# Splitting three projections into fp32r halves, centring by a matrix, and rotating before the norm

**Profiler page.** One profiled execution on the slowest core, in us unless ns is written; L12 is line 12 of the kernel. 1 busy time (PEld: TensorE's weight loads), 2 busy tenths in 40 slices (PEclk: granted clock), 3 DMA queues, 4 the chain that ended last, 5 costly groups with the idle time before them and its releaser, 6 DMA issues.

```text
span 224.6 us, 5124 instructions; the slowest of 8 cores (220.8 to 224.6 us)
## 1 busy us (share of the span) xinstructions
PE 203.9 (91%) x1738; PEld 135.0 (60%) x1738; DVE 184.0 (82%) x370; ACT 172.0 (77%) x504; POOL 92.8 (41%) x73
## 2 busy tenths in 40 slices
PE   5796888957599999999999999999999999999992
PEld 5564545434267757655775576557756867776661
DVE  2648869998697888978999794999788996976784
ACT  4489978872847998499869897978788697987740
POOL 0010254516454134593563919941952676101100
PEclk9859999985659999999999999999999999999999
DMA  4999100220000020000200020011000200100001
GB/s 121 235 201 360 70 3 0 47 47 3 0 0 0 4 48 3 0 4 0 47 3 4 1 47 3 0 24 27 3 0 0 50 6 14 36 0 3 23 23 47
DMA packets 5274, 8.46 MB, mean 38 GB/s; under 512 B 1025, under 2 KB 2946, under 8 KB 5250
## 3 DMA queue, kind: packets, MB, share of 16 engines
q1 hardware_dynamic: 5106, 7.76, 13.0%
q10 hardware_dynamic: 144, 0.39, 0.5%
HBM read 5.53 MB, written 0.52 MB: 27 GB/s over the span
## 4 chain that ended last, share of the span: by engine, by line
PE 72%; DVE 9%; ACT 7%; issue 6%; DMA 2%; SPq 1%; DVEq 0%; ACTq 0%
PE ps L433 10%; PE ps L548 10%; PE ps L480 7%; PE ps L450 7%; PE ps L524 6%; PE ps L489 6%; PE ps L440 5%; PE ps L559 4%; PE ps L505 4%; PE ps L463 3%; DMA x_row<-in_x 2%; PE ps L509 2%; DVE ss L924 2%; PE ps L511 2%; PE ps L532 2%
## 5 line engine op out<-in xcount | busy, mean ns | idle before, releaser
L710 ACT ACTIVATE prob<-ps,nmax 128x128 f32<-128x128 f32 x128 | 45.1, 394 | 5.8 <-DVE nmax L965 5.8
L1154 POOL TENSOR_TENSOR qk_w<-qk_n,rot 128x512 f32<-128x512 f32 x20 | 31.1, 1580 | 21.2 <-DVE qk_n L950 21.0
L433 PE MATMUL ps<-wq,X 128*128 128x512 f32 x64 | 31.3, 626 | 3.5 <-DVE work L848 2.8
L710 ACT ACTIVATION_READ_ACCUMULATOR prob<-ps,nmax 128x1 f32 x128 | 29.9, 234 | 0.0
L1165 POOL TENSOR_TENSOR prob<-prob,lrec 128x1024 f32<-128x1024 f32 x8 | 18.8, 2349 | 21.5 <-DVE lrec L972 21.5
L548 PE MATMUL ps<-work,w1s 128*128 128x256 f32 (+1 forms) x96 | 24.1, 390 | 0.0
L965 DVE TENSOR_REDUCE nmax<-ps 128x8 f32<-128x1024 f32 x16 | 19.5, 1217 | 3.6 <-PE ps L480 3.6
L433 PEld LDWEIGHTS ps<-wq,X 128*128 128x128 f32 x64 | 12.2, 198 | 16.4 <-issue 10.7
L450 PE MATMUL ps<-idf,qk_u 128*128 128x128 f32 x128 | 19.4, 297 | 2.7 <-DVE qk_u L1009 1.8
L651 ACT ACTIVATE qk_sq<-ps 128x1024 f32<-128x1024 f32 x16 | 16.4, 1034 | 6.9 <-PE ps L433 6.8
L450 PEld LDWEIGHTS ps<-idf,qk_u 128*128 128x128 f32 x128 | 15.9, 152 | 8.4 <-issue 5.3
(11 more groups left out here) (129 smaller groups left out, 442.1 us busy)
## 6 DMA issues: line engine op xcount, KB each, us to landing
V<-V SPq DMA_DIRECT2D x16, 128.0 KB, 2.3
wq<-in_wqkv SPq DMA_DIRECT2D x2, 768.0 KB, 10.1
w1s<-in_w SPq DMA_DIRECT2D x2, 341.0 KB, 11.1
x_row<-in_x SPq DMA_DIRECT2D x4, 128.0 KB, 5.3
X<-in_xT SPq DMA_DIRECT2D x1, 512.0 KB, 7.0
wos<-in_wo SPq DMA_DIRECT2D x1, 512.0 KB, 10.1
outT<-X SPq DMA_DIRECT2D x4, 128.0 KB, 1.9
wmods<-in_wmod ACTq DMA_DIRECT2D x1, 384.0 KB, 3.7
```

The lines of the kernel that those rows point to most:

```text
L433: last = mm(ps[:, bank_of[f"q_proj{t}", u] + j, :], X[:, u % SEQS, TILE * t:TILE * t + TILE], wq[:, u // SEQS, INNER * j:INNER * j + INNER ...
L710: last = f(prob[:, t, h, :], ps[:, bank_of[f"s_mm{t}", u] + h // 4, o], ACT.Exp, bias=nmax[:, t, h:h + 1], accum_out=lsum[:, t, h:h + 1])
L1154: last = g.tensor_tensor(both(qk_w[:, t, :])[:, :, :, a], both(qk_n[:, t, :])[:, :, :, b], rot[:, u // SEQS, t, 2:4, a].unsqueeze(2).broad ...
```

**Old kernel.**

- time, median of 3 (range): 225.74 us (225.56 to 226.73)
- profiled execution: time / span of the slowest core: 226.41 us / 224.6 us
- spans of the 8 cores: 220.8 to 224.6 us
- busy: TensorE products (PE), 1738 records: 203.9 us (91%)
- busy: TensorE weight loads (PEld): 135.0 us (60%)
- busy: VectorE (DVE), 370 instructions: 184.0 us (82%)
- busy: ScalarE (ACT), 504 instructions: 172.0 us (77%)
- busy: GpSimd (POOL), 73 instructions: 92.8 us (41%)
- chain that ended last: PE 72%, DVE 9%, ACT 7%, issue 6%, DMA 2%

**Computes.**

```python
def _layer(x, wqkv, qs, ksc, wo, lg, lb, w1, b1, w2, b2):   # 8 heads of 64, window 64
    h = shift_token(x)                       # features 64..127 come from the token before
    q, k, v = jnp.split(h @ wqkv, 3, axis=-1)
    q = l2norm(q) * qs;  k = l2norm(k) * ksc
    q, k = rotary_xpos(q, k)
    o = local_attention(q, k, v)             # softmax over this window and the one before
    x = x + o @ wo
    h = shift_token(x)
    h = (h - h.mean(-1)) / jnp.sqrt(h.var(-1) + 1e-05) * lg + lb
    a, g = jnp.split(h @ w1 + b1, 2, axis=-1)
    return x + (a * jax.nn.gelu(g, approximate=False)) @ w2 + b2

def reference(x, ...):
    h = layernorm(x) * (1 + ca) + sa         # sa, ca, ga, sb, cb, gb from c
    x = x + ga * mixer(h)                    # tanh/sigmoid gates, a scan over tokens, a layernorm, + h
    h = layernorm(x) * (1 + cb) + sb
    return x + gb * ffn(h)                   # the two layers above
```

**Change tried.** The q, k, v projections and the MLP's first projection take both operands as a high part (a copy rounded to float32r) and a low part (what the rounding left), and sum three products per output in place of one fp32 product. Copies and subtractions that make the parts of the weights (once per layer) and of the activations (per unit) are added on ScalarE, VectorE and GpSimd. A matrix `centre` (identity minus 1/128) replaces the mean product, and the subtractions are gone. `ln_g` is multiplied into w1 and `ln_b @ w1` added to b1. The rotation reads the projections from PSUM ahead of the norm, and the norm's factor is multiplied in afterwards, for q and k apart. Some buffers get two copies, one gets fewer, and all four engine orders and bank lists are new.

```diff
             def q_proj(u, t):
                 take_bank(f"q_proj{t}", u)
-                layer_input(u)
+                pe.wait_ge(sig["h_lo"], u + 1)
+                pe.wait_ge(sig["wq_lo"], u // SEQS + 1)
+                l, p, tok = u // SEQS, u % 2, slice(TILE * t, TILE * t + TILE)
                 for j in range(2):
-                    last = mm(ps[:, bank_of[f"q_proj{t}", u] + j, :], X[:, u % SEQS, TILE * t:TILE * t + TILE],
-                              wq[:, u // SEQS, INNER * j:INNER * j + INNER], start=True, stop=True)
+                    o, dst = slice(INNER * j, INNER * j + INNER), ps[:, bank_of[f"q_proj{t}", u] + j, :]
+                    mm(dst, h_hi[:, p, tok], wq_lo[:, l, o], start=True, stop=False)
+                    mm(dst, h_lo[:, p, tok], wq_hi[:, l, o], start=False, stop=False)
+                    last = mm(dst, h_hi[:, p, tok], wq_hi[:, l, o], start=False, stop=True)
                 last.then_inc(sig[f"q_proj{t}"], 1)
...
             def c_up(u, k):
...
-                    last = mm(dst, w1s[:, l, o], crstd[:, b, :], start=True, stop=True)
+                    mm(dst, w1_lo[:, l, o], f_hi[:, p, :], start=True, stop=False)
+                    mm(dst, w1_hi[:, l, o], f_lo[:, p, :], start=False, stop=False)
+                    last = mm(dst, w1_hi[:, l, o], f_hi[:, p, :], start=False, stop=True)
...
             def c_mean(u):
...
-                mm(seq("c_mean", u), avg[:], X[:, u % SEQS, 0:L], start=True, stop=True).then_inc(sig["c_mean"], 1)
+                mm(seq("c_mean", u), centre[:], X[:, u % SEQS, 0:L], start=True, stop=True).then_inc(sig["c_mean"], 1)
...
+            def wq_high(l):
+                dve.wait_ge(sig["layer1_in" if l else "wq_in"], 32 if l else 16)
+                v.tensor_copy(wq_hi[:, l, :], wq[:]).then_inc(sig["wq_hi"], 1)
+
+            def w1_high(l):
+
+                dve.wait_ge(sig["b1_mm"], l + 1)
+                v.tensor_scalar(w1_hi[:, l, :], w1s[:, l, :], vec[:, V_LN_G + l:V_LN_G + l + 1], None, ALU.mult).then_inc(sig["w1_hi"], 1)
...
+                v.tensor_copy(h_hi[:, u % 2, :], X[:, u % SEQS, 0:L]).then_inc(sig["h_hi"], 1)
...
+            def wq_low(l):
+                dve.wait_ge(sig["wq_hi"], l + 1)
+                v.tensor_tensor(wq_lo[:, l, :], wq[:], wq_hi[:, l, :].bitcast(F32), ALU.subtract).then_inc(sig["wq_lo"], 1)
+
+            def h_low(u):
+                dve.wait_ge(sig["h_hi"], u + 1)
+                v.tensor_tensor(h_lo[:, u % 2, :], X[:, u % SEQS, 0:L], h_hi[:, u % 2, :].bitcast(F32), ALU.subtract)\
+                    .then_inc(sig["h_lo"], 1)
...
-            def normed(u, t):
-                dve.wait_ge(sig[f"qk_newton{t}"], 4 * u + 4)
...
-                v.tensor_tensor(heads(qk_n[:, t, :], 2 * HEADS), two(f"q_proj{t}", u).rearrange("p b (h d) -> p (b h) d", h=HEADS),
-                                rn[:, t, :].unsqueeze(2).broadcast_to([128, 2 * HEADS, DH]),
-                                ALU.mult).then_inc(sig[f"qk_n{t}"], 1)
...
             def rotate_cos(u, t):
-                dve.wait_ge(sig[f"qk_n{t}"], u + 1)
+                dve.wait_ge(sig[f"qk_sq{t}"], u + 1)
...
-                v.tensor_tensor(both(qk_u[:, t, :]), both(qk_n[:, t, :]),
+                v.tensor_tensor(both(qk_u[:, u % 2, t, :]), two(f"q_proj{t}", u).rearrange("p j (h d) -> p j h d", h=HEADS),
                                 rot[:, u // SEQS, t, 0:2, :].unsqueeze(2).broadcast_to([128, 2, HEADS, DH]), ALU.mult)\
                     .then_inc(sig[f"rot_u{t}"], 1)
...
+            def normed(u, t, which):
+
+                dve.wait_ge(sig[f"rot{t}"], u + 1)
+                dve.wait_ge(sig[f"qk_newton{t}"], 4 * u + 4)
+                x = heads(qk_u[:, u % 2, t, INNER * which:INNER * which + INNER], HEADS)
+                r = rn[:, u % 2, t, HEADS * which:HEADS * which + HEADS].unsqueeze(2).broadcast_to([128, HEADS, DH])
+                v.tensor_tensor(x, x, r, ALU.mult).then_inc(sig[f"{'qk'[which]}_unit{t}"], 1)
```

More of the change, by code:

```diff
@@ L62 @@
[L62 to L66, removed]
@@ new lines @@
+        b_var1.0@3 b_T0.2@0 b_x.1@3 b_z.1@4 b_x.2@5 b_dtmm.1@3 b_mean2.0@4 b_z.2@5 b_dtmm.2@3 b_var2.0@1
+        b_T0.3@5 b_mean1.1@3+1 b1_mm.0@1+1 b_var1.1@4 q_proj0.0@1+2 b_mean1.2@4 q_proj1.0@6 b_mean2.1@3
+        b_var1.2@0 b_var2.1@0+1 b_x.3@1 b1_mm.1@2 v_proj0.0@6 b_dtmm.3@1 b_z.3@3 v_proj1.0@7 q_proj1.1@3+1
+        q_proj0.1@0 b_mean2.2@2 v_proj0.1@6 b_var2.2@5 kT_mm0.0@5 qT_mm1.0@3 b_mean1.3@7 v_proj1.1@6 kT_mm1.0@0
+        qT_mm0.0@3 b_var1.3@1 s_mm1.0@4 s_mm0.0@2 q_proj0.2@0 b_mean2.3@7 kT_mm0.1@4 q_proj1.2@5 v_proj0.2@0
@@ new lines @@
+        c_down.0@5 s_mm0.3@6 oT_mm1.2@5 pT_mm01.2@4 pT_mm00.2@3 q_proj0.4@0 q_proj1.4@3 oT_mm0.2@2 v_proj1.4@6
+        c_up2.1@5 c_up0.1@7 wo_mm.2@2 c_up1.1@6 c_mean.2@2 pT_mm00.3@7 pT_mm10.3@5 v_proj0.4@6 c_var.2@7
+        pT_mm11.3@5 pT_mm01.3@3 c_down.1@4 oT_mm1.3@5 oT_mm0.3@4 q_proj1.5@0 q_proj0.5@3 wo_mm.3@5 c_up0.2@2
+        v_proj0.5@0 c_up2.2@1 c_up1.2@5 c_mean.3@6 kT_mm0.4@7 qT_mm1.4@0 c_var.3@3 kT_mm1.4@4 qT_mm0.4@2
+        v_proj1.5@5 c_down.2@1 s_mm0.4@6 c_up0.3@4 c_up2.3@1 c_up1.3@5 s_mm1.4@2 q_proj1.6@0 c_down.3@5
@@ new lines @@
+        pT_mm11.6@5 v_proj0.7@6 oT_mm0.6@7 c_up2.4@5 c_up1.4@0 oT_mm1.6@7 c_up0.4@4 pT_mm01.7@2 pT_mm00.7@7
+        wo_mm.6@3 pT_mm11.7@1 pT_mm10.7@2 c_mean.6@3 oT_mm0.7@7 c_var.6@2 oT_mm1.7@1 c_up2.5@4 c_up1.5@0
+        wo_mm.7@7 c_up0.5@3 c_mean.7@7 c_up1.6@5 c_var.7@2 c_up0.6@3 c_down.4@0 c_up2.6@4 c_down.5@7 c_up0.7@5
+        c_up1.7@7 c_up2.7@3 c_down.6@4 c_down.7@3""",
+    "scalar": """
+        table_gelu.0 half_tanh.0 table_exp.0 b_ln0.0 b_rstd0.0 table_gelu.0 b_tanh.0 b_dt.0 b_decay.0 b_gate.0
+        table_exp.0 b_ln0.1 b_rstd0.1 b_ln0.2 b_ln0.3 b_sq1.0 b_rstd0.2 b_rstd0.3 b_xs.0 b_ln1.0 b_rstd1.0
+        table_gelu.0 b_tanh.1 b_gate.1 b_tanh.2 b_dt.1 b_sq2.0 b_decay.1 b_gate.2 b_dt.2 b_decay.2 table_exp.0
+        b_ln2.0 b_rstd2.0 b_sq1.1 b_xs.1 b_hB.0 b_ln1.1 h_hi.0 w1_hi.0 b_rstd1.1 wq_hi.1 qk_sq0.0 b_sq1.2 b_xs.2
+        qk_sq1.0 b_sq2.1 b_ln1.2 b_rstd1.2 b_ln2.1 b_rstd2.1 table_gelu.0 b_tanh.3 b_hB.1 b_dt.3 h_hi.1
+        b_decay.3 b_gate.3 table_exp.0 qk_ln1.0 qk_ln0.0 qk_r1.0 qk_r0.0 b_xs.3 qk_sq1.1 v_sb0.0 qk_sq0.1
+        b_sq2.2 w1_hi.1 b_ln2.2 b_rstd2.2 v_sb1.0 v_sb0.1 b_sq1.3 qT1.0 kT0.0 kT1.0 b_hB.2 b_ln1.3 b_rstd1.3
+        h_hi.2 qT0.0 qk_ln0.1 qk_ln1.1 qk_r0.1 qk_r1.1 s_exp1.0 qk_sq0.2 v_sb1.1 s_exp0.0 qk_sq1.2 b_sq2.3
+        qk_ln0.2 pT11.0 kT1.1 b_ln2.3 qT0.1 pT00.0 qk_ln1.2 qk_r0.2 qk_r1.2 b_rstd2.3 pT10.0 qT1.1 b_hB.3 h_hi.3
+        oT1.0 s_exp0.1 qk_sq1.3 s_exp1.1 qk_sq0.3 kT1.2 v_sb0.2 pT00.1 qT0.2 qk_ln1.3 c_sq.0 pT01.1 pT10.1
+        c_ln.0 qk_r1.3 c_rstd.0 kT0.2 qT1.2 qk_ln0.3 qk_r0.3 pT11.1 oT0.1 c_hi.0 s_exp1.2 s_exp0.2 table_gelu.0
+        c_gelu1.0 c_gelu0.0 qT0.3 c_gelu2.0 c_sq.1 table_exp.0 c_ln.1 c_rstd.1 s_exp1.3 s_exp0.3 qk_sq1.4
+        qk_sq0.4 oT0.2 v_sb1.4 table_gelu.0 c_gelu0.1 c_gelu2.1 c_gelu1.1 c_sq.2 pT00.3 pT10.3 table_exp.0
+        c_ln.2 qk_ln1.4 pT11.3 qk_ln0.4 pT01.3 c_rstd.2 h_hi.5 qk_r0.4 qk_r1.4 oT0.3 oT1.3 c_hi.2 qk_sq1.5
+        qk_sq0.5 v_sb0.4 table_gelu.0 c_gelu0.2 c_gelu2.2 v_sb0.5 c_gelu1.2 c_sq.3 table_exp.0 c_ln.3 c_rstd.3
+        qT0.4 kT0.4 kT1.4 qk_ln1.5 qk_r1.5 qk_ln0.5 qk_r0.5 qT1.4 table_gelu.0 c_gelu0.3 c_gelu2.3 c_gelu1.3
+        table_exp.0 s_exp0.4 qk_sq1.6 s_exp1.4 qk_sq0.6 qT1.5 kT0.5 pT00.4 qk_ln1.6 qk_sq1.7 qk_ln0.6 kT1.5
+        qk_r0.6 qk_r1.6 pT01.4 pT10.4 s_exp0.5 pT11.4 oT0.4 qk_sq0.7 s_exp1.5 pT00.5 v_sb1.6 pT01.5 qk_ln1.7
+        qk_r1.7 qT1.6 c_sq.4 kT0.6 c_ln.4 qk_ln0.7 c_rstd.4 qk_r0.7 pT11.5 pT10.5 oT0.5 kT1.6 s_exp0.6 kT0.7
+        s_exp1.6 qT1.7 kT1.7 c_sq.5 c_hi.4 s_exp0.7 c_ln.5 c_rstd.5 pT11.6 s_exp1.7 table_gelu.0 c_gelu0.4
+        c_gelu1.4 v_sb0.7 pT00.7 pT01.7 pT10.7 c_sq.6 c_gelu2.4 table_exp.0 c_ln.6 oT0.7 c_rstd.6 table_gelu.0
+        c_gelu2.5 c_hi.6 c_gelu1.5 c_gelu0.5 c_sq.7 table_exp.0 c_ln.7 c_rstd.7 table_gelu.0 c_gelu0.6 c_gelu1.6
+        c_hi.7 c_gelu2.6 c_gelu1.7 c_gelu0.7 c_gelu2.7""",
@@ new lines @@
+    "vector": """
+        consts_set.0 silu_set.0 b_stats.0 b_aggr.0 mod_first.0 b_xn0.0 b_stats.1 b_h.0 centre_set.0 vec_set.0
+        b_stats.2 outer_set.0 b_aggr.1 mod_set.0 b_aggr.2 b_a.0 b_w.0 b_stats.3 b_scan.0 b_g.0 b_xn0.1 b_aggr.3
+        b_h.1 b_xn0.2 b_h.2 b_xn1.0 b_x1.0 b_xn0.3 wq_hi.0 b_a.1 b_w.1 b_scan.1 b_a.2 b_g.1 wq_lo.0 b_xn2.0
+        b_w.2 b_scan.2 b1_set.0 h_lo.0 b_g.2 b_h.3 b_xn1.1 b_x1.1 rot_u0.0 rot_w0.0 rot_u1.0 rot_w1.0 b_xn2.1
+        qk_ss0.0 qk_ss1.0 b_xn1.2 b_w.3 h_lo.1 b_a.3 qk_clip0.0 qk_clip1.0 w1_lo.0 b_scan.3 qk_na0.0 qk_na1.0
+        b_g.3 qk_nb0.0 qk_nb1.0 b1_set.1 qk_nc0.0 qk_nc1.0 b_x1.2 rot_u1.1 rot_w1.1 rot_u0.1 rot_w0.1 qk_ss1.1
+        b_xn2.2 qk_ss0.1 qk_clip1.1 rot1.1 qk_clip0.1 s_max1.0 b_xn1.3 qk_na0.1 qk_na1.1 qk_nb0.1 b_x1.3
+        qk_nc0.1 qk_nb1.1 w1_lo.1 qk_nc1.1 k_unit0.1 s_max0.0 s_rec1.0 rot_u0.2 rot_w0.2 qk_ss0.2 s_rec0.0
```

(169 more changed lines are left out.)

229 lines of the change are left out of this document (71 added, 158 removed), and 5 rows, old and new, of the table FREED_BY.

**Predicted.** The prediction took TensorE to bound the kernel through both layers. Its products save 12 to 13 us, VectorE about breaks even, and most of the saving reaches the end: 226 minus 12 is 214 us, range 203 to 223.

**Effect.** Change in run time: -3.7%.

The kernel takes 217.61 us (median of 4, 217.22 to 218.76) where the kernel before takes 226.24 in the same runs: a ratio of 0.963 (95% interval 0.957 to 0.970), 8.6 us less. The profiled execution's spans go from 220.8 to 224.6 us down to 213.0 to 215.6 us.

A forecast was written before the change was run, and what follows sets the result against it.

The forecast's parts named there:

- The term for the products: TensorE's q, k, v and MLP products: three fp32r passes for one fp32 product save 12 to 13 us in all.
- a quarter of an fp32 product per pass: TensorE's q, k, v and MLP products: three passes cost three quarters, 12 us less on 48.1 and about 6 on 25.
- the 0.32 us that a bf16 mask product seemed to take: Single-pass price on TensorE for 512 columns: three such passes take 0.95 us and save nearly nothing.
- up to 6 us were allowed for: MLP products on TensorE: about 6 us less on 25 us, if the extra weight loads stay hidden.
- TensorE falls to about 191 us: TensorE over the whole kernel: falls to about 191 us, while VectorE stays near 184 us.
- Most of the saving should reach the end, less a little for tighter waits: Whole kernel: most of TensorE's saving shortens the total, 226 minus 12 is 214 us.
- the fall to 0.64 from 45 to 66 us: Way from mixer into first layer: short of TensorE work, VectorE busy 18.3 of 21 us, clock at 0.64.
- ScalarE rose by 3 us, as said: ScalarE over the whole kernel: gains a few us of work and does not lead.
- it was to break even: VectorE: 19.4 us of norm goes, 13.7 us of sine and 5 us of cosine steps come; near 184 us.
- GpSimd was to gain: GpSimd over the whole kernel: gains more work than ScalarE's few us and does not lead.
- The rival that would have given 262 us: TensorE products: fp32r costs 0.49 us each, three 1.47 for 0.98, kernel about 262 us; chance of slower 0.12.

**Why the prediction came near, and which steps failed.**

**The main cause is the price of the three projections on TensorE.** With the whole change in place but one fp32 product where it has three fp32r products, the kernel took 226.2 us, the time of the kernel before (ratio 1.002); with the three products it takes 217.6. In the traces an fp32 product of 512 columns in a row holds TensorE for 0.86 us and the three that replace it for 0.74; the 256-wide ones go from 0.45 to 0.38 us. Over 48 products of each kind that is about 9 us, and TensorE's busy time between these two kernels falls by 10.9 us (206.7 to 195.8, mean of the cores). The prediction argued this way, said 12 to 13 us from TensorE and 214 us in all, and the time, 217.6 us, lies in its range of 203 to 223.

**The term for the products, 12 to 13 us, was a little too large.** It was set between two bounds, a quarter of an fp32 product per pass and the 0.32 us that a bf16 mask product seemed to take. Both divided a group's busy time by its number. So the fp32 product stood at 0.98 us where it takes 0.86 from start to start, and the saving of a quarter was counted on the larger price. The mask products come in pairs: such a pair shows 0.59 us of busy time, and the next kind starts 0.52 us after it. In a row a 512-wide fp32r pass takes 0.229 us, 0.25 with the ends of the row. For the MLP, up to 6 us were allowed for and 3.1 came.

**"TensorE falls to about 191 us" failed, and that the total still came near is in part luck.** TensorE is busy 197.1 us on the slowest core. The forecast left out what the change adds there, among it the 24 records of `ln_b @ w1` and four more idle products (eight records). With fp32 products the changed kernel's TensorE is busy 206.7 us, 4.4 more than before. So from the kernel before to the one after its busy time fell by only 6.5 us, mean of the cores (202.3 to 195.8), half of the forecast. Its idle time, which was to grow a little, fell by 1.7 us (20.2 to 18.5): ahead of the first output projection it shrank by 2.9 us, and the forecast had no term for that.

**"Most of the saving should reach the end, less a little for tighter waits" held in the new order: 8.6 of 10.9 us.** TensorE's idle time grew by 2.0 us between the kernel with fp32 products and the one with three fp32r products (16.5 to 18.5). A small part of that are the subtractions that make the low parts: without them the idle time was 18.0 us and the kernel took 216.5 us, 1.1 less. The step held only because of the rest of the change, to which the prediction gave no part in the gain. With the three products put into the old kernel and nothing else, TensorE lost 8.7 us of work, its idle time grew by 4.2, and the time fell by 4.6 us, to 221.2. Of these 4.2 us, 2.5 lie between the first and the last output projection (1.4 to 3.9 us; the longest new wait, 1.3 us, is for VectorE's copy of the transposed keys), where the new order lost 0.6 (1.7 to 2.3). And in the old order the cheaper products leave the first output projection where it was, at 75 us: the waits ahead of it are for a sum of VectorE's rotation (2.2 us) and for the PSUM bank that its subtraction frees (2.8 us). In the new order they bring it 2.4 us forward (79.0 to 76.6).

**The clock was read and then left out of the sum.** The prediction named the fall to 0.64 from 45 to 66 us, with no price. Filling the idle places of that stretch in the kernel before with 25 products that compute nothing held the clock at 1.00 and took 2.6 us off, 226.3 to 223.7. In the new order the clock is at 1.00 there too, and TensorE has more to do: it is busy 17.8 us of 21, not 14.4. That this gain does not show in the kernel with fp32 products, at 226.2 us, means that the rest also costs about as much; its added TensorE work, 4.4 us, is the likely payer, which was not tried by itself. Four more projections of 512 columns stand ahead of the first output projection in the new order, 4 x 0.86 = 3.4 us, so its later start with fp32 products (79.0 against 75.1) and its shorter stretch behind (126.8 against 129.9) are mostly the same work moved.

**Of the other engines, one was right and two were not.** ScalarE rose by 3 us, as said. VectorE fell by 5 us where it was to break even. GpSimd was to gain and stayed at 92.8 us: what it gave up, 40.5 us of rotations and 11.1 us of multiplications in the layer norms, weighs as much as what it took on, 28.4 us of half-norms, 13.7 us more of softmax normalisations and rotation sums, and 9.2 us of low parts.

**The rival that would have given 262 us** was that one fp32r product costs what one record of an fp32 product costs, 0.49 us by busy time. From start to start an fp32 record takes 0.43 us and an fp32r product 0.229, about half of that.

What stays open: which part of the rest (order, rotation ahead of the norm, banks freed earlier) makes the room for the second half of the products' gain. These parts were not tried apart.

**What to carry to other kernels.**

Price a product by the distance between starts in an unbroken row of its kind, with both ends of the row, and not by a group's busy time over its count: here the one read 0.86 against 0.74 us, and the other would have read a loss, 40.8 us for 31.3. What a saving on the fullest engine returns depends on the waits that it opens: 10.9 us off TensorE's busy time returned 8.6 us in the new order, 8.7 us returned 4.6 in the old, and with one fp32r product in place of three a further 20.6 us returned 3.0. Before a larger rewrite, look for a stretch with a low granted clock and ask what would fill it; 25 idle products on free banks were worth 2.6 us by themselves.
